# Score products of a diffusion transformer block issued as four 32-column products inside the attentions

### What does this kernel compute?

```python
B, S, _ = x.shape                      # 8, 512, 256
c6 = silu(c) @ Wc + bc                 # shifts, scales and gates, one row per item
xm = _modulate(_ln(x), sh_msa, sc_msa)
q, k, v = ...                          # xm @ W + b, reshaped to (B, S, 16, 16)
w = softmax(einsum('bqhc,bkhc->bhqk', q / 16, k), axis=-1)
y = einsum('bhqk,bkhc->bqhc', w, v).reshape(B, S, H)
x = x + g_msa * (y @ Wo + bo)
xm2 = _modulate(_ln(x), sh_mlp, sc_mlp)
x = x + g_mlp * (gelu(xm2 @ W1 + b1) @ W2 + b2)
```

### What does the change do?

Inside the attention loop each transposed score product and each score block is issued as four products of 32 weight columns, each writing 32 output partitions of the same PSUM bank with the same moving operand. Score blocks outside the attentions, and the first transposed scores of each attention, stay one product of 128 columns. The semaphore is incremented by the last of the four.

```diff
+            def columns(out, weights, moving):
+
+                for n in range(4):
+                    m = pe.matmul(out[32 * n:32 * n + 32, :], weights[:, 32 * n:32 * n + 32], moving, start=True, stop=True,
+                                  skip_group_check=True)
+                return m
+
+            def whole(out, weights, moving):
+
+                return pe.matmul(out, weights, moving, start=True, stop=True)
+
...
-            def scores(i, par, blocks):
+            def scores(i, par, blocks, product=whole):
...
-                    pe.matmul(ps[:, banks[n], :], qst[1 - par][0:MROW, h, t * P:(t + 1) * P], kst[1 - par][0:MROW, h, :],
-                              start=True, stop=True).then_inc(s_done, 1)
+                    product(ps[:, banks[n], :], qst[1 - par][0:MROW, h, t * P:(t + 1) * P], kst[1 - par][0:MROW, h, :]).then_inc(s_done, 1)
...
-            def transposed_scores(b, par, s, p):
+            def transposed_scores(b, par, s, p, product=whole):
...
-                    m = pe.matmul(ps[:, q, :], kst[par][0:KROWS, G * g + q, kt * P:(kt + 1) * P],
-                                  qst[par][0:KROWS, G * g + q, :], start=True, stop=True)
+                    m = product(ps[:, q, :], kst[par][0:KROWS, G * g + q, kt * P:(kt + 1) * P], qst[par][0:KROWS, G * g + q, :])
...
-                            scores(i - 1, 1 - par, min(last, old) - first)
-                            scores(i, par, min(last, old + new) - max(first, old))
+                            scores(i - 1, 1 - par, min(last, old) - first, columns)
+                            scores(i, par, min(last, old + new) - max(first, old), columns)
...
-                                transposed_scores(i, par, s, p)
+                                transposed_scores(i, par, s, p, columns)
```

### Where does the old version spend its time?

One profiled execution on the slowest core, in us unless ns is written; L12 is line 12 of the kernel. 1 busy time (PEld: TensorE's weight loads), 2 busy tenths in 40 slices (PEclk: granted clock), 3 DMA queues, 4 the chain that ended last, 5 costly groups with the idle time before them and its releaser, 6 DMA issues.

```text
span 757.6 us, 10607 instructions
## 1 busy us (share of the span) xinstructions
PE 707.5 (93%) x3967; PEld 384.3 (51%) x3967; DVE 569.9 (75%) x1019; ACT 392.1 (52%) x463; POOL 216.4 (29%) x162
## 2 busy tenths in 40 slices
PE   4798989869999999999999999999999998998986
PEld 2451223432268524872378326852487226812976
DVE  4779688949886898789787998689877976721563
ACT  5420566117752576347742775267634773398221
POOL 1455010200334130620353033503072122230444
PEclk9875799859999999999999999999999999999999
DMA  8589100781049301861067303940185102011110
GB/s 305 193 245 271 41 30 16 245 189 56 29 136 268 103 28 53 268 175 39 29 222 187 112 20 135 247 132 29 36 278 138 56 29 74 24 63 46 56 36 28
DMA packets 59839, 88.36 MB, mean 117 GB/s; under 512 B 6246, under 2 KB 47740, under 8 KB 56716
## 3 DMA queue, kind: packets, MB, share of 16 engines
q1 hardware_dynamic: 59788, 87.69, 38.1%
HBM read 49.35 MB, written 38.06 MB: 115 GB/s over the span
## 4 chain that ended last, share of the span: by engine, by line
PE 74%; DVE 12%; DMA 6%; issue 3%; ACT 2%; SPq 2%; POOL 1%; DVEq 0%; ACTq 0%; POOLq 0%
PE ps L687 15%; PE ps L664 14%; PE ps L695 13%; PE ps L599 12%; PE ps L840 7%; DVE mx L993 6%; PE ps L844 3%; PE ps L771 3%; PE ps L636 2%; DMA kst<-parts_scratch 2%; PE ps L806 1%; DMA qst<-mrow 1%; PE ps L776 1%; ACT prob L545 1%; PE ps L816 1%
## 5 line engine op out<-in xcount | busy, mean ns | idle before, releaser
L993 DVE TENSOR_REDUCE mx<-ps 128x1 f32<-128x512 f32 x512 | 335.2, 685 | 59.0 <-PE ps L664 57.3
L545 ACT ACTIVATE prob<-ps 128x1024 f32<-128x1024 f32 x256 | 249.1, 1022 | 154.0 <-PE ps L695 153.9
L664 PE MATMUL ps<-kst,qst 96*128 96x512 bf16 x512 | 197.6, 409 | 12.0 <-DVE mx L993 9.6
L695 PE MATMUL ps<-qst,kst 98*128 98x512 bf16 x512 | 152.4, 387 | 3.5 <-DMA qst<-mrow 2.7
L687 PE MATMUL ps<-prob,vaug 128*32 128x512 f32 x1024 | 137.3, 608 | 1.6 <-ACT prob L545 0.6
L664 PEld LDWEIGHTS ps<-kst,qst 96*128 96x128 bf16 x512 | 45.9, 98 | 171.5 <-DVE mx L993 111.7
L487 POOL TENSOR_TENSOR hl<-z,hh 128x512 fp32r<-128x512 f32 x64 | 82.4, 1288 | 135.4 <-DVE hh L1125 135.4
L586 ACT ACTIVATE z<-ps,bias_t 128x512 f32<-128x512 f32 x64 | 44.0, 687 | 125.7 <-PE ps L844 120.6
L433 POOL TENSOR_TENSOR rstd<-vare,mhalf 128x4 f32<-128x4 f32 x16 | 16.7, 1046 | 255.1 <-DVE vare L920 255.1
L695 PEld LDWEIGHTS ps<-qst,kst 98*128 98x128 bf16 x512 | 47.1, 99 | 67.8 <-ACT prob L545 22.1
L477 POOL TENSOR_TENSOR prob<-prob 128x512 bf16<-128x512 f32 x32 | 38.1, 1197 | 129.1 <-DVE prob L1067 128.1
(11 more groups left out here) (106 smaller groups left out, 831.6 us busy)
## 6 DMA issues: line engine op xcount, KB each, us to landing
parts_scratch<-prob SPq DMA_DIRECT2D x32, 384.0 KB, 3.0
qst<-parts_scratch SPq DMA_DIRECT2D x16, 768.0 KB, 9.4
kst<-parts_scratch SPq DMA_DIRECT2D x16, 768.0 KB, 14.5
parts_scratch<-prob SPq DMA_DIRECT2D x32, 256.0 KB, 3.1
y_scratch<-rb SPq DMA_DIRECT2D x32, 256.0 KB, 2.0
xa<-in_x_dram SPq DMA_DIRECT2D x8, 512.0 KB, 4.5
parts_scratch<-prob SPq DMA_DIRECT2D x32, 128.0 KB, 2.9
xd<-in_x_dram SPq DMA_DIRECT2D x8, 512.0 KB, 3.3
```

Source lines behind the costliest of these rows:

```text
L545: act.activation(prob[:, s % 2, 2 * p:2 * p + 2, :], ps[:, 2 * p:2 * p + 2, :], ACT.Exp, scale=1.0 / DH).then_inc(exp_done, 1)
L664: pe.matmul(ps[:, banks[n], :], qst[1 - par][0:MROW, h, t * P:(t + 1) * P], kst[1 - par][0:MROW, h, :], start=True, stop=True).then_inc(s_ ...
L695: m = pe.matmul(ps[:, q, :], kst[par][0:KROWS, G * g + q, kt * P:(kt + 1) * P], qst[par][0:KROWS, G * g + q, :], start=True, stop=True)
L993: dve.tensor_reduce(mx[:, t, h:h + 1], ps[:, banks[n], :], AXX, ALU.max).then_inc(max_done, 1)
```

### How fast was the old version?

| | before |
|---|---|
| median of 3 executions | 760.88 us (759.65 to 761.23) |
| the profiled execution's own time | 759.4 us |
| its span in the trace | 757.6 us |
| TensorE (PE) busy | 707.5 us, 93% |
| VectorE (DVE) busy | 569.9 us, 75% |
| ScalarE (ACT) busy | 392.1 us, 52% |
| GpSimd (POOL) busy | 216.4 us, 29% |
| instructions in the trace | 10607 |
| largest shares of the chain that ended last | L687 15%, L664 14%, L695 13%, L599 12% |

### What happened to the run time?

Faster: a run takes 2.3% less time than it did.

| | before | after |
|---|---|---|
| median | 760.61 us (759.65 to 761.23, 4 executions) | 743.61 us (742.95 to 744.03, 4 executions) |
| ratio after to before | | 0.9773, 95% interval 0.9751 to 0.9795 |
| span in the trace | 757.6 us | 742.1 us |
| PE busy | 707.5 us, 93% | 684.8 us, 92% |
| instructions in the trace | 10607 | 15491 |

The changed kernel is 17.0 us faster, 2.2 to 2.5%.

What follows compares the result with a forecast made beforehand. The prediction took TensorE to bound the middle attentions. It counted 11 us saved there and about 1 us each in the last and first attentions: 760.9 - 13 = 748 us, range 738 to 766 us.

Steps and rivals of the forecast that it cites:

- TensorE is the limit in the middle attentions: Middle attentions: TensorE is busy 39.74 of 40 us, so what a step costs TensorE sets its length.
- The two gaps of a step: Before and behind the value products: about 0.095 and 0.09 us lost as the array drains when tiling changes; both go.
- The gap ahead: Between the last score product and the value products: start possible at 342.895, actual at 342.99, about 0.095 us lost.
- The one behind: Between the value products' end, put at 343.90, and the next score block at 343.99: another 0.09 us lost.
- the charge for the narrow products: Score products in a step: four of 32 columns priced like one of 128, perhaps 0.01 us more for each of seven.
- 16 steps of each middle attention gain: Six middle attentions of 16 steps, each step gaining 0.12 to 0.19 us, give 12 to 18 us.
- VectorE takes back part: Middle attentions: VectorE, at 91% of the stretch, adds waits for free banks; 11 us counted of 12 to 18 us.
- The first attention and the last: The last, near ScalarE's 27.64 of 30 us, gives 1 us; the first, full of maxima, gives as little.
- The way to the slower side: Score blocks' quadrupled loads and products miss the 0.215 us pace, 0.05 us more per block: 777 us; slower given 0.23.

### Why was the prediction right, and which sizes were off?

The main cause of the 17.0 us (760.61 to 743.61 us): TensorE loses about 0.11 us wherever two products in a row use different column tilings, that is a different number of weight columns for each product. A full step of an attention has seven score products, whose weights had 128 columns, and the products with the values, which are issued in groups of 32 columns. So each step had two such places, one ahead of the value products and one behind them. The change leaves none inside the steps. (It adds one at the start of each middle attention, where the first narrow score block follows an fp32 product of 128 columns 0.10 us later than the whole one did (1.24 us against 1.14 us behind the start of those products). That costs nothing, because the first value products wait for VectorE anyway.) The length of a step where TensorE is the limit, from one group of value products to the next, by the number of changes in it:

| how the score products are issued | changes in a step | step, us | kernel, us |
|---|---|---|---|
| all in 32-column products (the change) | 0 | 2.38 | 743.61 |
| all whole (before) | 2 | 2.62 | 760.61 |
| only the blocks beside the value products in 32-column products | 2 | 2.60 | 759.28 |
| all in 64-column products | 2 | 2.63 | 763.17 |
| only the score blocks in 32-column products | 4 | 2.81 | 776.29 |
| only the transposed scores in 32-column products | 6 | 3.05 | 797.77 |

The last two kernels, timed in one execution each, are slower than before though they have more narrow products. The Trainium skill, in TensorEngine Tiling (Array Packing), section Tiling Modes, says that a change of the tiling mode drains TensorE, and a change of tile alone does not. The traces agree on where time is lost, at each change and nowhere within one tiling, and they add the price. Whether the array runs empty there they do not show.

Point by point:

- **TensorE is the limit in the middle attentions.** Right. It was busy 41.51 of 41.77 us before, and the chain of waits of a full step (each piece followed back to what released it) held nothing else.
- **The two gaps of a step are changes of tiling and go.** Right in kind, as the table shows.
- **Their size, 0.095 and 0.09 us, less 0.01 us for each of seven score products, net 0.12 to 0.19 us a step.** Too small; measured were 0.24 us. The gap ahead was right (0.10 us of the 0.24). The one behind was estimated from the start of the last of the eight passes of the value products, which is itself 0.02 us late after a change (the second four passes start 0.454 us after the first four before, and 0.431 us after): in the chain the eight passes fell from 1.00 to 0.86 us, a loss of 0.14 us. And the charge for the narrow products was nearly absent: the seven score products, 28 narrow ones, hold the chain for 1.52 us, 0.217 us for each four, against 0.215 us for one of 128 columns.
- **16 steps of each middle attention gain.** Too many. The first value products wait, with the change and without, until VectorE has read the residual of the item before out of their PSUM bank, and start 3.56 us after the first exponential in both kernels. The end of the attention waits for ScalarE's last exponential. With the row maxima taken over half of the columns in both kernels, so that VectorE is no limit in between, a middle attention saved 3.08 us: 13 distances between value products at 0.24 us, 0.10 us in the first and -0.12 us in the last.
- **VectorE takes back part, 11 us remain in six middle attentions.** Right in kind, somewhat low: 13.7 us remained (2.87, four times 1.95, and 3.01), or 12.8 us without the 0.90 us that the second attention gained ahead of its first value products, which are not shown to come from the change. With the row maxima halved in both kernels the saving of one attention rose from 1.95 to 3.08 us, so VectorE took back 1.1 us. In the seventh attention, where it has less normalising to do (35.05 us of work before instead of 37.85), 3.01 us were saved with whole maxima.
- **The first attention and the last give about 1 us each.** The last did (1.16 us; ScalarE has 31.56 of 33.21 us there). The first gave 2.38 us. The prediction took it for bound by VectorE; but its early steps have eight score products and were bound by TensorE at 2.83 us (value products at 86.14 and 88.97 us), and they take 2.59 us with the change. That is what TensorE needs for them (also 2.59 us with the row maxima halved), and four row maxima on VectorE, 1.30 us each two, take as long.
- **The way to the slower side: narrow loads and products that miss the pace of 0.215 us.** It did not happen. A load of 98 x 32 took 97 ns, as one of 98 x 128 did (99 ns), and the four loads of a product together took 0.10 to 0.11 us.

The sum was 748 us and the time 743.6, inside 738 to 766 us. The mechanism was right. That the sum came so near is in part luck: the step's gain was sized too small and the steps that gain were counted too many, which offset each other. Of the 4 us that the sum still fell short of the gain, over half came from the first attention (1.4 us more than counted) and from the second attention's start (0.90 us).

### What carries over to other kernels?

Where small products with 32 weight columns alternate with whole ones in a tight loop, count the changes of tiling, not the products: each cost 0.11 us here, about half of a whole product of 512 bf16 columns. Convert all of the loop to the tiling of the small products, or nothing: converting part of it added changes and made the kernel 15 and 37 us slower, or only moved them and left it within 2 us, and 64-column products beside 32-column ones brought nothing. And before pricing such a gain, look at how much room the next engine has: VectorE with 37.85 us of work in a stretch of 41.77 kept about a third of it (1.1 of 3.1 us).

### What did the runs show of the hardware?

- Four bf16 products of 32 weight columns with the same 512 moving columns run in the time of one of 128: 0.217 us a group in the chain, and 0.39 to 0.40 us from the first start to the last end, where one takes 0.38. The Trainium skill, in TensorE: Matmul & The Clock Gate, section Part 3: Packing small matmuls, puts the span at the duration of one product plus some 4 ns for each further tile. By that an estimate for four is 0.39 us here; the traces agree.
- Across a change of tiling no weight load ran ahead, in the kernel before and in four others with such changes. TensorE's loads in the kernel before:

```profile
342.03 0.32 PEld L695 LDWEIGHTS ps<-qst,kst 98*128 98x128 bf16 x2
342.47 0.10 PEld L664 LDWEIGHTS ps<-kst,qst 96*128 96x128 bf16 x1
342.99 0.16 PEld L687 LDWEIGHTS ps<-prob,vaug 128*32 128x32 f32 x8 [0.43 <-issue]
343.98 0.10 PEld L664 LDWEIGHTS ps<-kst,qst 96*128 96x128 bf16 x1 [0.84 <-DVE mx L993]
```

  Within one tiling a load starts some 0.2 us ahead of its product (342.03 and 342.25, 342.47 and 342.68); across a change they start together (342.99; 343.98 and 343.99), in either direction and with 64 columns too, to within 0.01 us. With the blocks beside the value products in the same tiling, the value products' loads ran ahead (343.17 and 343.38). The lost 0.11 us is about the length of one load. Whether it is the array running empty or that load coming into the open was not tried, and stays open.
- Two products of 64 columns were slightly worse than one of 128 (1.64 against 1.62 us for seven score products, with two changes of tiling in each step). No cause was looked for.
